# Second hop of two graph layers computed turned, with layer two projected by nodes before its hops

**Profile.** How to read it: one execution, slowest core, us unless ns; L and a number is a source line. 1 busy time by engine, 2 the same in 40 slices (tenths; PEclk the granted TensorE clock), 3 DMA queues, 4 the chain that set the end, 5 groups by cost and what they waited for, 6 DMA issues and landing times.

```text
span 5033.1 us, 77031 instructions
## 1 busy us (share of the span) xinstructions
PE 3864.4 (77%) x21642; PEld 3174.9 (63%) x21657; DVE 1446.9 (29%) x4756; ACT 1109.0 (22%) x2151; POOL 2440.1 (48%) x2482
## 2 busy tenths in 40 slices
PE   5500097899999889977777755888997999889996
PEld 5400085789799759945555444664555888768885
DVE  7500097810000010044442433441233222122222
ACT  3200047300000000001346266005442111111111
POOL 0777787874000000027776365770001777647774
PEclk8555599999799759955555555557897555555555
DMA  3300025389478348911224233115562222312222
GB/s 134 69 2 2 15 100 202 125 271 301 149 248 277 127 164 285 293 72 45 64 73 81 84 93 87 30 26 163 202 231 89 52 53 52 42 43 54 51 53 30
DMA packets 439148, 570.46 MB, mean 113 GB/s; under 512 B 262015, under 2 KB 286226, under 8 KB 433394
## 3 DMA queue, kind: packets, MB, share of 16 engines
q1 hardware_dynamic: 358162, 472.36, 29.6%
q0 software_dynamic: 79712, 82.19, 8.3%
q10 hardware_dynamic: 1152, 14.48, 0.7%
HBM read 440.96 MB, written 127.84 MB: 113 GB/s over the span
## 4 chain that ended last, share of the span: by engine, by line
PE 42%; POOL 33%; issue 13%; ACT 6%; DVE 4%; DMA 2%; ACTq 1%; DVEq 0%; POOLq 0%; SPq 0%
POOL arena L623 25%; PE ps L757 17%; POOL records_p L581 8%; PE ps L777 6%; PE ps L719 6%; PE ps L917 3%; PE ps L826 2%; PE ps L908 1%; PE ps L806 1%; ACT arena L1097 1%; PE ps L921 1%; PE ps L828 1%; ACT ps L1101 1%; PE ps L975 1%; PE ps L948 1%
## 5 line engine op out<-in xcount | busy, mean ns | idle before, releaser
L623 POOL DMA_INDIRECT arena<-table,arena x1664 | 1582.4, 951 | 1082.3 <-DMA table<-arena 531.9
L806 PE MATMUL ps<-arena 128*128 128x64 f32 x3328 | 790.2, 426 | 236.0 <-ACT arena L1143 113.8
L806 PEld LDWEIGHTS ps<-arena 128*128 128x128 f32 x3328 | 733.1, 329 | 320.2 <-issue 308.1
L757 PE MATMUL ps<-arena 128*128 x7500 | 847.9, 276 | 13.6 <-DMA arena<-adj 13.5
L757 PEld LDWEIGHTS ps<-arena 128*128 128x128 f32 x7500 | 846.3, 193 | 17.5 <-DMA arena<-adj 11.1
L719 PE MATMUL ps<-arena 128*128 128x256 f32 x1456 | 343.4, 393 | 466.2 <-DVE arena L1435 417.7
L719 PEld LDWEIGHTS ps<-arena 128*128 128x128 f32 x1456 | 278.2, 195 | 532.5 <-issue 495.5
L612 POOL DMA_DIRECT2D table<-arena x10 | 5.5, 551 | 1097.9 <-DVE arena L1565 1011.2
L602 POOL DMA_INDIRECT records_d<-arena,slot_d x391 | 463.2, 1185 | 121.2 <-issue 118.0
L581 POOL DMA_INDIRECT records_p<-arena,slot_p x391 | 379.5, 971 | 233.9 <-issue 123.1
L826 PE MATMUL ps<-arena 128*128 128x256 bf16 x728 | 285.3, 392 | 183.1 <-ACT ps L1101 107.3
(11 more groups left out here) (255 smaller groups left out, 3784.0 us busy)
## 6 DMA issues: line engine op xcount, KB each, us to landing
arena<-adj SPq DMA_DIRECT2D x750, 320.0 KB, 3.5
adj<-arena SPq DMA_DIRECT2D x25, 1600.0 KB
arena<-cnt_s SPq DMA_DIRECT2D x50, 800.0 KB, 4.3
arena<-cnt_d SPq DMA_DIRECT2D x50, 800.0 KB, 4.4
arena<-table,arena POOLq DMA_INDIRECT x1664
arena<-records_d SPq DMA_DIRECT2D x104, 256.0 KB, 3.1
records_d<-arena SPq DMA_DIRECT2D x16, 884.0 KB, 13.3
arena<-records_d ACTq DMA_DIRECT2D x8, 1768.0 KB, 9.6
```

What stands on the lines that cost most here:

```text
L623: nc.gpsimd.indirect_dma_start(out=msg_ring[:, s, j * F:(j + 1) * F], out_offset=None, in_=tables[n], in_offset=bass.IndirectOffsetOnAxis( ...
L757: last = nc.tensor.matmul(ps[:, c:c + P], adj_ring[:, j, k * P:(k + 1) * P], of[:, bass.ds(b, 1), :].rearrange("p a d -> p (a d)"), start= ...
L806: last = nc.tensor.matmul(ps[:, bass.ds(c, d)], sel_ring[:, s, j, :], rhs, start=False, stop=False, skip_group_check=True)
```

**Old kernel.**

| | us |
|---|---|
| median of three runs | 5051.74 |
| profiled execution, its time | 5034.86 |
| its span | 5033.1 |
| TensorE matmul busy | 3864.4 (77%) |
| VectorE busy | 1446.9 (29%) |
| ScalarE busy | 1109.0 (22%) |
| GpSimd busy | 2440.1 (48%) |
| matmul line of the six hops (L757), 7500 instructions | 847.9 |

**Task.**

```python
def tag_layer(x, rows, cols, vals, W, b, k, activation):
    fstack = [x]
    for _ in range(k):                              # k = 2
        fstack.append(spmm(rows, cols, vals, fstack[-1]))   # A @ features
    h = jnp.concatenate(fstack, axis=-1) @ W.T + b
    if activation:
        h = jnp.where(h >= 0, h, 0.01 * h)
    return h

h = tag_layer(x, ..., W1, b1, activation=True)
h = tag_layer(h, ..., W2, b2, activation=True)
h = tag_layer(h, ..., W3, b3, activation=False)
x = layernorm(x + h)
```

**Modification.** The second hop of layers one and two takes the features of a node block as weights and streams the matrix row (up to 512 columns at a time), so that its sums come out by feature and not by node. Layer one turns its input beside that hop, and makes its output by feature. Layer two uses A(h W1 + A(h W2)) + h W0: h is multiplied with W1 and W2 first, by nodes, the first hop runs on h W2, h W1 is added, and the turned hop adds onto h W0 in PSUM. Layer three's products come straight from the output by feature. The biases of layers one and two are added by ScalarE with the eviction.

```diff
+SPAN = [slice(k * BANK, min((k + 1) * BANK, ROWS)) for k in range(-(-ROWS // BANK))]
+CUTS = sorted({k * BANK for k in range(1, NSPAN)} | {j * CHB * P for j in range(NCH)} | {ROWS})
+PIECES = [[(c0, c1) for c0, c1 in zip([0] + CUTS[1:], CUTS[1:]) if j * CHB * P <= c0 < (j + 1) * CHB * P] for j in range(NCH)]
+DUOS = -(-NB // 2)
...
+            def first_layer(w):
+                for k in range(NSPAN):
+                    nc.tensor.matmul(ps[:, SPAN[k]], w, hT[:, SPAN[k]], start=True, stop=False, skip_group_check=True)
+
+            def turned_hop(n, of, c, d):
+                m = DENSE.index(n)
+                pe.wait_ge(hop_in, m + 1)
+                pe.wait_ge(acc_saved, n)
+                if n == 1:
+                    zero_acc(n)
+                else:
+                    first_layer(w_tag2[:, 0, :])
+                for b in range(NB):
+                    for j in range(NCH):
+                        pe.wait_ge(adj_in[j], 16 * (NB * m + b + 1))
+                        for c0, c1 in PIECES[j]:
+                            last = nc.tensor.matmul(ps[0:d, c0:c1], of[:, b, c:c + d],
+                                                    adj_ring[:, j, c0 - j * CHB * P:c1 - j * CHB * P],
+                                                    start=False, stop=False, skip_group_check=True)
+                            if b == NB - 1 and c1 % BANK == 0 and c1 < (j + 1) * CHB * P:
+                                last.then_inc(span_done, 1)
+                        last.then_inc(adj_used, 1)
+                    if n == 1 and b < NSPAN:
+                        if b:
+                            pe.wait_ge(xy_out, b)
+                        for k in range(4 * b, min(4 * b + 4, NB)):
+                            last = nc.tensor.transpose(ps[:, 7 * BANK + (k - 4 * b) * P:7 * BANK + (k - 4 * b + 1) * P],
+                                                       xf[:, k, :], ident[:, :])
+                        last.then_inc(xy_turned, 1)
+
+            def layer_one():
+                pe.wait_ge(xy_out, NSPAN)
+                for k in range(NSPAN):
+                    pe.wait_ge(y_out[k % 2], k // 2 + 1)
+                    nc.tensor.matmul(ps[:, SPAN[k]], w_tag1a[:, :], xyT[:, SPAN[k]], start=True, stop=False,
+                                     skip_group_check=True)
+                    nc.tensor.matmul(ps[:, SPAN[k]], w_tag1b[:, :], yT[:, SPAN[k]], start=False, stop=True,
+                                     skip_group_check=True).then_inc(h_made, 1)
+
+            def hop_products(u, w, d):
+                for q in range(DUOS):
+                    pe.wait_ge(h_out, u * NSPAN + q // 2 + 1)
+                    if q < NSPAN:
+                        pe.wait_ge(h_copied, u * NSPAN + q + 1)
+                    if q >= 8:
+                        pe.wait_ge(z_out[q % 2], u * len(range(q % 2, DUOS, 2)) + (q - 8) // 2 + 1)
+                    for i, b in enumerate(range(2 * q, min(2 * q + 2, NB))):
+                        c0 = q % 8 * BANK + i * d
+                        last = nc.tensor.matmul(ps[:, c0:c0 + d], hT[:, b * P:(b + 1) * P], w, start=True, stop=True,
+                                                skip_group_check=True)
+                    last.then_inc(z_made, 1)
...
             dense_pass(0, xf)
-            dense_pass(1, xf)
-            project("tag1", [xf, agg], [w_tag1a[:, :], w_tag1b[:, :]], b_tag1[:, :])
-            pe.wait_ge(product_out, NG * 1)
-            dense_pass(2, h1)
-            dense_pass(3, hop)
-            project("tag2", [h1, hop, agg], [w_tag2[:, k, :] for k in range(3)], b_tag2[:, :])
-            project("tag3", [xf], [flat(w_tag3)], b_tag3[:, :])
-            pe.wait_ge(product_out, NG * 3)
+            turned_hop(1, xf, F, F)
+            layer_one()
+            hop_products(0, w_tag2[:, 1:3, :].rearrange("p k n -> p (k n)"), 2 * HID)
+            dense_pass(2, xf)
+            turned_hop(3, hop, 0, HID)
+            hop_products(1, flat(w_tag3), 3 * F)
             dense_pass(4, agg)
             dense_pass(5, agg)
...
+            for k in range(NSPAN):
+                act.wait_ge(h_made, k + 1)
+                nc.scalar.activation(hT[:, SPAN[k]], ps[:, SPAN[k]], ACT.Identity, bias=b_tag1[:, :]).then_inc(h_copied, 1)
+            for q in range(1, DUOS, 2):
+                act.wait_ge(z_made, q + 1)
+                nc.scalar.copy(xf[:, both(q), :], duo(q, 2 * HID)[:, :, HID:2 * HID])
+                nc.scalar.copy(agg[:, both(q), :], duo(q, 2 * HID)[:, :, 0:HID]).then_inc(z_out[1], 1)
...
+            def leaky_layer(u):
+                for k in range(NSPAN):
+                    dve.wait_ge(h_copied, u * NSPAN + k + 1)
+                    v.scalar_tensor_tensor(hT[:, SPAN[k]], hT[:, SPAN[k]], SLOPE, hT[:, SPAN[k]], ALU.mult, ALU.max)\
+                        .then_inc(h_out, 1)
...
-            v.tensor_copy(hop, dense_sums(0, HID)).then_inc(acc_saved, 1)
+            v.tensor_tensor(hop, dense_sums(0, HID), agg[:, :, :], ALU.add).then_inc(acc_saved, 1)
```

More of the change, by code:

```diff
@@ L99 @@
 PROJ = {
-    "tag1": dict(k=[HID, F], d=HID, d2=0),
-    "tag2": dict(k=[HID, HID, HID], d=HID, d2=0),
-    "tag3": dict(k=[HID], d=3 * F, d2=0),
     "rgcn1": dict(k=[F], d=TYPES * F, d2=ROOTW),
@@ L116, with natural @@
     _tr += NG * len(_p["k"])
+SPAN = [slice(k * BANK, min((k + 1) * BANK, ROWS)) for k in range(-(-ROWS // BANK))]
+NSPAN = len(SPAN)
+SPANS_OPEN = sum(s.stop % (CHB * P) > 0 for s in SPAN)
+TURNED = [1, 3]
+CUTS = sorted({k * BANK for k in range(1, NSPAN)} | {j * CHB * P for j in range(NCH)} | {ROWS})
+PIECES = [[(c0, c1) for c0, c1 in zip([0] + CUTS[1:], CUTS[1:]) if j * CHB * P <= c0 < (j + 1) * CHB * P] for j in range(NCH)]
+DUOS = -(-NB // 2)
+def natural(n):
+    return n + 1 - sum(t <= n for t in TURNED)
 def last_chunk_of(d):
@@ L225, in gnn_kernel @@
         h64 = at(8000, NB * F).rearrange("p (b d) -> p b d", b=NB)
-        h1 = at(9600, NB * HID).rearrange("p (b d) -> p b d", b=NB)
-        part = h1
         hop = at(12800, NB * HID).rearrange("p (b d) -> p b d", b=NB)
+        part = hop
+        hT, xyT, yT = at(9600, ROWS), at(12800, ROWS), at(4800, ROWS)[0:F]
         r64 = at(1600, NB * F).rearrange("p (b d) -> p b d", b=NB)
@@ L271, in gnn_kernel @@
         w_appa = [weight(F, HID) for k in range(2)]
-        b_tag1 = weight(1, HID)
-        b_tag2 = weight(1, HID)
-        b_tag3 = weight(1, 3 * F)
+        b_tag1 = weight(P, 1)
+        b_tag2 = weight(P, 1)
+        b_tag3 = weight(P, F)
         b_root = [weight(P, F) for k in range(2)]
@@ L298, in gnn_kernel @@
         zero_f = node(BANK)
-        xT = node(3 * GB * P).rearrange("p (k c) -> p k c", k=3)
+        xT = node(2 * GB * P).rearrange("p (k c) -> p k c", k=2)
         mean, var, std, rstd, cnt, has = (node(NB) for _ in range(6))
@@ L374, in gnn_kernel @@
         u_in = [sem(f"u_in{k}") for k in range(UR)]
+        xy_turned = sem("xy_turned")
+        xy_out = sem("xy_out")
+        span_done = sem("span_done")
+        y_out = [sem(f"y_out{e}") for e in range(2)]
+        h_made = sem("h_made")
+        h_copied = sem("h_copied")
+        h_out = sem("h_out")
+        z_made = sem("z_made")
+        z_out = [sem(f"z_out{e}") for e in range(2)]
         half_made = [sem(f"half_made{h}") for h in range(2)]
@@ L413, in gnn_kernel, with wait_span, both, duo @@
         edge_table = records_d.rearrange("(p t) r -> p t r", p=P)
+        def wait_span(eng, n, k):
+            row_end = NCH + NCH * NB * (DENSE.index(n) + 1)
+            if SPAN[k].stop % (CHB * P) == 0:
+                eng.wait_ge(adj_used, row_end - NCH + SPAN[k].stop // (CHB * P))
+            else:
+                ends = [j for j in range(k + 1) if SPAN[j].stop % (CHB * P)]
+                eng.wait_ge(span_done, TURNED.index(n) * SPANS_OPEN + len(ends))
+        def both(q):
+            return slice(2 * q, min(2 * q + 2, NB))
+        def duo(q, d):
+            n = both(q).stop - 2 * q
+            return ps[:, q % 8 * BANK:q % 8 * BANK + n * d].rearrange("p (b d) -> p b d", d=d)
         pair_table = records_p.rearrange("(p t) r -> p t r", p=P)
@@ L484, in _ @@
                 (w_tag3, a["L0_W3T"].rearrange("(k p) n -> p k n", p=HID)),
-                (b_tag1, a["L0_b1"]), (b_tag2, a["L0_b2"]), (b_tag3[:, 0:F], a["L0_b3"]),
+                (b_tag1, a["L0_b1"].rearrange("o n -> n o")), (b_tag2, a["L0_b2"].rearrange("o n -> n o")),
+                (b_tag3, a["L0_b3"].to_broadcast([P, F])),
             ]
@@ L528, in _ @@
                     wait_counts(sp)
-                    sp.wait_ge(acc_done, GATHERS[1] + 1)
+                    sp.wait_ge(acc_done, natural(GATHERS[1]))
                     for r in range(4 * NB):
@@ L893, in run_pass, with project @@
                 close_pass()
-            def project(name, inputs, weights, bias=None):
+            def project(name, inputs, weights):
                 q = PROJ[name]
@@ L917, in project @@
```

(78 more changed lines are left out.)

**Predicted.** TensorE was taken to bound the kernel around the change. Gains of 50 us (layer one) and 140 us (layers two and three) sum to 190 us, with up to 6 more from turned hops: 5052 to about 4860 us, range 4835 to 4900.

**Outcome.** The kernel now needs 2.6% less time.

The changed kernel takes 4917.22 us (median of four, 4911.91 to 4921.24) against 5050.9 us: a ratio of 0.9735, 95% interval 0.9718 to 0.9752. It is 134 us faster where about 190 us were forecast, and 17 us above the upper end of the range. The profiled execution took 4918.77 us, its span 4916.9 us.

A forecast was written before the change was run, and what follows sets the result against it.

The forecast's parts named there:

- the projections between the hops: Work between hops where nothing else runs: 79 us after hop two, 94 + 60 after hop four, at clock 0.50 to 0.52.
- The sum: Gains of 50 us in layer one and 140 us in layers two and three: 190 us, and up to 6 more.
- The clock, the doubt in the forecast: If the clock falls in the new products, they take twice as long and 30 us of the gain are lost.
- the strongest way to slower: Clock stays at half in both turned hops, 280 us each, kernel 5140 us; chance of slower 0.02.
- the forecast gain: 190 us saved at the projections, 5052 becoming about 4860 us.
- One for one: Savings in the projections between the hops move the end equally, because every later stage starts after them.
- The first term of layer two: Streams 3,200 columns in 5.6 us, in place of a zeroing of 2.8 us.
- The 25 turns in hop two: Turns inside hop two cost 25 x 0.15 us = 4 us, taken off layer one's gain.
- the 6 us that were held possible: Extra gain from the turned hops: the same 80,000 columns in ten pieces a row, 140 us each, at best 137.

**Why the prediction was right about the hops and wrong about the time.**

The forecast was 4860 us, 4835 to 4900; the kernel took 4917 us.

**The main cause of the gain: the projections between the hops went from 233 us to about 35 us.** They took 79 us after hop two and 154 us after hop four, at half the clock; the new products take 25.5 and 9.1 us. The sum named exactly these terms: 12,800 columns at the hops' 1.75 ns a column and 3 us of ends, 25 us in all; 8.4 + 2 us for layer three. The clock, the doubt in the forecast, stayed at 1.00 in both, and in the turned hops, so that the strongest way to slower (280 us a hop) did not come about. With the tables behind the weights moved so that they are read fast again, the kernel took 4861.11 us, 184.5 us less than the 5045.65 us of the kernel before beside it; the forecast gain was 190. That 4861 us lies 1 us from the forecast is luck in part: the kernel before was 6 us faster in these runs, and smaller errors of both signs, given below, offset one another.

**The step that failed: a term put at nothing.** The prediction said that what is saved between the hops moves the end one for one, and its sum had no term for the stages outside the hops. One for one held: from the start of hop one to the end of hop six 183 us were saved. But the stage that builds the adjacency matrix, which the change does not touch, took 56 us longer. The biases, stored in 66 words where they had 448, stand in front of a table that TensorE's sequencer reads in that stage, and the table moved to an address 8 bytes off. Each of its 91 loads of eight words then took 1.98 us in place of 0.59 us. With the tables 14 words higher and nothing else changed, the load took 0.59 us, hop one began at 1036 us in place of 1090, and the time was 4861 us. With the tables of the kernel before 8 bytes higher, its time went from 5045.65 to 5101.94 us. With 32 bytes it stayed (5046.6 us).

Of 91 x 1.39 = 126 us of longer loads, 56 reached the end. They did so almost wholly where TensorE had run with hardly a hole before (0.6 us in all): its first 43 groups of products took 40 us more and its last 26 took 14 us more. The 22 groups between, where it already waited 47 us for ScalarE to empty and clear the sums, took only 2 us more. The rest was hidden, behind the products (3.72 us a group) or those waits.

No row that the prediction rests on pointed to the slower load; the diff did, in the lines that resize the biases. What the profile before could show is where the stage had no reserve: in a stretch without a hole, what delays TensorE's sequencer can reach the end.

**Smaller terms.** The first term of layer two took 7.0 us, at a clock of 0.80 after the 3.7 us wait for the sums, against a forecast 5.6. The 25 turns in hop two took 0.6 us for every four, near 4 us in all as forecast. The turned hops brought none of the 6 us that were held possible, though their products did run faster: in hop four they took 136.8 us where a natural hop has 140, but 3.6 us of waits for matrix chunks came in; in hop two the turns used the gain up. And hop five, the first after layer three, gave some back: it now lasts 1705.9 to 1876.9 us, 171 us, against 160 before (1843.3 to 2003.3). TensorE's timeline of the changed kernel there:

```profile
1705.94 5.74 PE L796 MATMUL ps<-arena 128*128 x50
1717.91 2.50 PE L796 MATMUL ps<-arena 128*128 x10 [6.23 <-DMA arena<-adj]
...
1743.18 2.50 PE L796 MATMUL ps<-arena 128*128 x10 [2.65 <-DMA arena<-adj]
1747.09 129.98 PE L796 MATMUL ps<-arena 128*128 x1140 [1.41 <-DMA arena<-adj]
```

In this hop TensorE stood idle for 20.4 us, waiting for matrix chunks, where it was 13.5 us before. The other 4 us are slower products: ten instructions between two waits took 2.50 us, against 1.14 us in the long row, and there were six such tens where there had been four. In the same 50 us ScalarE's queue loads 14.5 MB of edge records. Most likely the longer waits come from these loads, which now start together with the hop; no run took them away, so that cause is argued and not shown.

What stays open: why the first groups lost 0.9 us each and the last 0.5 us, and not the whole 1.39 us. The holes are 0.2 to 0.7 us in most rows and near 2.8 us in some; this fits a sequencer that loads ahead in the first case and cannot in the second, but it was not tried by itself.

**What to carry to other kernels.**

A change has two parts, what it computes and where it puts things: read every line of a diff that resizes a buffer, and list what lies behind it in memory. Before pricing a saving one for one, look for stages upstream in which the busy engine runs without a hole: 54 of the 56 us lost here came out of two such stretches, and 2 us out of one with waits. When a stage that the change does not touch gets longer, compare the sequencers' loads there line by line, then displace the data alone, in both kernels.

**What the runs showed of the hardware.**

A load of eight words from on-chip memory into TensorE's registers took 0.59 us with the table at its old start (in both kernels, whole steps of 64 bytes left out), at 16 bytes past it (the changed kernel) and at 32 (the kernel before), and 1.98 us at 8 bytes past it (both). A load of a single word took 0.31 us, and one of two words 0.54 us, at the old start as at 8 bytes past it. So the slow form of eight costs 247 ns a word, near the 269 ns a word of a load of two, and the fast one 74 ns; that the slow load falls apart into smaller ones is a reading of these numbers. Other starts were not tried.

The Trainium skill, page "Runtime: NRT & Kernel Launch", section "Instruction fetch mechanics", puts register loads at about 200 ns a register even in bulk; the page's section "The ~15µs preamble/postamble breakdown" calls them loads from HBM. The displaced load, at 247 ns a word, comes near that; the one in place, from on-chip memory, takes 74 ns a word, and here the measurement decides.

The Trainium skill, page "SBUF — State Buffer", section "Operand start alignment", asks that an operand start at a multiple of its element size, and says that this is about legality and not speed. The trace agrees: the table of 4-byte words started at a multiple of 4 bytes in every run, and was still read in 0.59 or in 1.98 us.
